# First attention: two of eight query tiles are turned on VectorE and by DMA instead of on TensorE

### Which function is being tuned?

```python
def _L0_attn_ref(X, Wq, bq, Wk, bk, Wv, bv, Wo, bo, gamma, beta, lam):     # X 2x1024x128, 16 heads of d = 64
    Q = jnp.einsum('bse,hec->bhsc', X, Wq) + bq[None, :, None, :]
    K = jnp.einsum('bse,hec->bhsc', X, Wk) + bk[None, :, None, :]
    V = jnp.einsum('bse,hed->bhsd', X, Wv) + bv[None, :, None, :]
    Q1, Q2 = (Q[..., :d], Q[..., d:])
    K1, K2 = (K[..., :d], K[..., d:])
    A1 = jnp.einsum('bhqd,bhkd->bhqk', Q1, K1) * s
    A2 = jnp.einsum('bhqd,bhkd->bhqk', Q2, K2) * s
    P = jax.nn.softmax(A1, axis=-1) - lam * jax.nn.softmax(A2, axis=-1)
    O = jnp.einsum('bhqk,bhkd->bhqd', P, V)
    Ocat = jnp.transpose(O, (0, 2, 1, 3)).reshape(O.shape[0], O.shape[2], -1)
    Y = Ocat @ Wo + bo
    ...

x = L0_attn_X
x = x + _L0_attn_ref(_layernorm(x), ...)      # the stage that the change touches
x = x + _L0_ffn_ref(_layernorm(x), ...)       # shared path and 8 experts
x = x + _L1_attn_ref(_layernorm(x), ...)      # second attention, 16 heads of 8
x = x + _L1_ffn_ref(_layernorm(x), ...)
return x
```

### What does the change do?

Query tiles 0 and 2 of each pass are no longer turned on TensorE. VectorE turns each in blocks of 32 by 32 in one instruction from E1 to a staging buffer (half of t1's memory each), at steps 3 and 5. Four DMAs store the blocks to DRAM, placing each block row at its keys' rows, and two DMAs load the tile from there into PT. PT's layout becomes (block of 32 queries, key piece, query), so that a PV matmul reads its 512 queries as 16 runs of 32, and ScalarE's copies of the other six tiles write that order. PV's eight pieces, two in each of steps 3 to 6 before, are dealt out 3, 1, 3, 1. Since t1 now stages tiles, GpSimd's iota into t1 moves from pass 1 to the end of the last pass. New semaphores: s_bt_ok (blocks turned), s_ptw_dma (stored), s_ptr_dma (loaded).

```diff
@@ -135,9 +135,10 @@
-        PT = [[v.rearrange("p (k q) -> p k q", k=4) for v in pair] for pair in (
+        PT = [[v.rearrange("p (x k q) -> p x k q", x=16, k=4) for v in pair] for pair in (
             (flat(t2), flat(t3)), (flat(va), acc[:, :, :, :].rearrange("p b s t -> p (b s t)")),
             (r16(16384, 4096).bitcast(F32), r16(20480, 4096).bitcast(F32)))]
+        stage = [flat(t1)[:, i * T:i * T + T] for i in range(2)]
         VS = [v.rearrange("p (k c) -> p k c", k=4) for v in (
@@ -157,6 +158,7 @@
         RB = (osb, rcp)
+        ptd = [nc.dram_tensor(f"ptd{i}", [128, T], F32, kind="Internal").ap() for i in range(2)]
         scr = nc.dram_tensor("scr", [2, HF], F32, kind="Internal").ap()
@@ -327,6 +332,13 @@
+        BY_DVE = (0, 2)
+        BY_PE = tuple(i for i in range(8) if i not in BY_DVE)
+        def turned(n, s):
+            return 2 * (len(BY_PE) * n + sum(i < s for i in BY_PE))
         def v_slot(p, b, i):
@@ -445,6 +457,27 @@
+            def store_blocks(n, i):
+                sp.wait_ge(s_bt_ok, 2 * n + i + 1)
+                if n >= 1:
+                    sp.wait_ge(s_ptr_dma[(n - 1) % 2], 64 * ((n - 1) // 2 + 1))
+                for j in range(4):
+                    sp.dma_start(ptd[i].rearrange("(m p) (b c) -> p m b c", m=4, b=4)[:, :, j, :],
+                                 stage[i][32 * j:32 * j + 32, :].rearrange("p (m c) -> p m c", m=4)).then_inc(s_ptw_dma, 16)
+            def load_turned(n, i):
+                sp.wait_ge(s_ptw_dma, 64 * (2 * n + i + 1))
+                if n >= 2:
+                    sp.wait_ge(s_pv_mm, n - 1)
+                elif n == 1:
+                    sp.wait_ge(s_wprep_ev, 6)
+                at = 4 * BY_DVE[i]
+                for k in range(2):
+                    sp.dma_start(PT[2 * n % 3][k][:, at:at + 4, :, :], ptd[i].rearrange(
+                        "p (b k c q) -> p b k c q", b=4, k=2, c=4)[:, :, k, :, :]).then_inc(s_ptr_dma[n % 2], 16)
             def swap_q(m):
@@ -479,7 +512,11 @@
                 if own:
+                    store_blocks(n, 0)
                     spread_r(n, 0)
+                    load_turned(n, 0)
+                    store_blocks(n, 1)
+                    load_turned(n, 1)
@@ -629,9 +666,6 @@
                                 allow_small_or_imprecise_dtypes=True))
-                    pool.wait_ge(s_xt_mm, 4)
-                    P.iota(t1[:, :, :].rearrange("p a b -> p (a b)"), [[1, N]], base=0, channel_multiplier=0,
-                           allow_small_or_imprecise_dtypes=True).then_inc(s_iota_ok, 1)
                 if (n, s) == (1, 5):
@@ -662,12 +696,19 @@
+            def count_tokens():
+                pool.wait_ge(s_ptw_dma, 128 * last0)
+                P.iota(t1[:, :, :].rearrange("p a b -> p (a b)"), [[1, N]], base=0, channel_multiplier=0,
+                       allow_small_or_imprecise_dtypes=True).then_inc(s_iota_ok, 1)
             scale_q(0)
                     prepare(n, s)
+                    if (n, s) == (last0 - 1, 6):
+                        count_tokens()
                     if s == 6 and b == 0 and h + 1 < H0:
@@ -782,7 +823,11 @@
                 if p == 0:
-                    at_least(act, s_tr_mm, 2 * (8 * n + s) - 6)
+                    prev, tile = (n, s - 4) if s >= 4 else (n - 1, s + 4)
+                    if tile in BY_DVE:
+                        act.wait_ge(s_bt_ok, 2 * prev + BY_DVE.index(tile) + 1)
+                    else:
+                        at_least(act, s_tr_mm, turned(prev, tile) + 2)
                 A.activation((E1, E2)[p][s % 4], PS[:, bank:bank + 2, :].rearrange("p a b -> p (a b)"), ACT.Exp,
@@ -790,12 +835,12 @@
                 half = s // 4
-                v = 2 * (8 * n + s) + i
-                act.wait_ge(s_tr_mm, v + 1)
-                if s % 4 == 0 and i == 0:
+                act.wait_ge(s_tr_mm, turned(n, s) + i + 1)
+                if s in (1, 4) and i == 0:
                     at_least(act, s_pv_mm, n - 1 + half)
-                A.activation(PT[(2 * n + half) % 3][i][:, :, (s % 4) * 128:(s % 4) * 128 + 128],
-                             TRB.rearrange("p (k q) -> p k q", k=4), ACT.Copy).then_inc(s_tr_ev, 1)
+                at = s % 4 * 4
+                A.activation(PT[(2 * n + half) % 3][i][:, at:at + 4, :, :].rearrange("p b k q -> p k b q"),
+                             TRB.rearrange("p (k b q) -> p k b q", k=4, b=4), ACT.Copy).then_inc(s_tr_ev, 1)
@@ -830,13 +875,13 @@
                         high_k(n + 1, 0)
-                    if later:
+                    if later and (s + 5) % 8 in BY_PE:
                         keep_t(m, (s + 5) % 8, 0)
                         keep_w(2 * s - 5)
-                    if later:
+                    if later and (s + 5) % 8 in BY_PE:
                         keep_t(m, (s + 5) % 8, 1)
@@ -1133,6 +1178,16 @@
+            def turn_blocks(n, i):
+                dve.wait_ge(s_sub_ok, 8 * n + BY_DVE[i] + 1)
+                if n == 0:
+                    dve.wait_ge(s_xt_mm, 4)
+                else:
+                    dve.wait_ge(s_ptw_dma, 64 * (2 * n + i - 1))
+                V.transpose(stage[i].rearrange("p (m k q) -> p k m q", m=4, k=8),
+                            E1[BY_DVE[i]].rearrange("p (k m q) -> p k m q", m=4, k=8)).then_inc(s_bt_ok, 1)
             def keep_v(v):
@@ -1178,6 +1233,8 @@
                         low_q(n + 1)
+                    if own and s in (3, 5):
+                        turn_blocks(n, s // 2 - 1)
                     if (n, s) == (1, 5):
@@ -1517,11 +1574,13 @@
                     pe.wait_ge(s_v_ev, 4 * (n // 4) + 2 * b + 2)
+                if j == 0:
+                    pe.wait_ge(s_ptr_dma[n % 2], 64 * (n // 2 + 1))
                 if j % 4 == 0:
-                    pe.wait_ge(s_tr_ev, 16 * n + 15 + j // 4)
+                    pe.wait_ge(s_tr_ev, turned(n, 7) + j // 4 + 1)
                 vt = v_slot(h // 2, b, j // 4)[:, j % 4, 64 * (h % 2):64 * (h % 2) + 64]
                 for half in range(2):
-                    mm = MM(MISC[64 * half:64 * half + 64, :], vt, PT[(2 * n + half) % 3][j // 4][:, j % 4, :],
+                    mm = MM(MISC[64 * half:64 * half + 64, :], vt, PT[(2 * n + half) % 3][j // 4][:, :, j % 4, :],
                             start=(j == 0), stop=(j == 7))
@@ -1596,7 +1655,7 @@
-            PIECES = {3: (0, 1), 4: (2, 3), 5: (4, 5), 6: (6, 7)}
+            PIECES = {3: (0, 1, 2), 4: (3,), 5: (4, 5, 6), 6: (7,)}
             for n in range(-1, last0 + 1):
@@ -1672,7 +1731,7 @@
                 pe.wait_ge(s_gm_ok, b + 1)
-                pe.wait_ge(s_tr_ev, 16 * last0)
+                pe.wait_ge(s_tr_ev, turned(last0, 0))
                 pe.wait_ge(s_x2_ok, b + 1)
```

More of the change, by code:

```diff
@@ L199, in two_layers @@
         s_tr_ev = sem("s_tr_ev")
+        s_bt_ok = sem("s_bt_ok")
+        s_ptw_dma = sem("s_ptw_dma")
+        s_ptr_dma = [sem(f"s_ptr_dma{i}") for i in range(2)]
         s_pv_mm = sem("s_pv_mm")
@@ L1508, in turn @@
                     pe.wait_ge(s_sub_ok, 8 * n + s + 1)
-                at_least(pe, s_tr_ev, 2 * (8 * n + s) + i)
+                at_least(pe, s_tr_ev, turned(n, s) + i)
                 for j in range(4):
```

### Where does the old version spend its time?

The page is one execution under the profiler, slowest core; times in us unless marked ns, Lnnn a source line. Parts: engine busy times, 40 slices in busy tenths (PEclk is TensorE's granted clock), DMA queues, the critical chain, the costliest instruction groups (busy, mean ns, idle before and its releaser), DMA issues.

```text
span 1665.8 us, 27976 instructions
## 1 busy us (share of the span) xinstructions
PE 1543.7 (93%) x10479; PEld 641.2 (38%) x10479; DVE 1316.4 (79%) x2043; ACT 1266.0 (76%) x2039; POOL 976.0 (59%) x655
## 2 busy tenths in 40 slices
PE   5899999999999999999999999997575999999985
PEld 2444444444444444444444444434452222222223
DVE  6687887778877787878877788778958989999946
ACT  4788888888888888888888888884531888888872
POOL 2798887888878888788888888782022000111111
PEclk9999999999999999999999999998777999999997
DMA  4010011100111011110111111100001110000001
GB/s 125 20 34 24 22 28 25 37 23 23 28 34 28 24 26 25 34 26 23 29 23 34 28 23 26 26 19 6 1 12 29 27 34 15 16 15 16 15 15 32
DMA packets 51055, 43.67 MB, mean 26 GB/s; under 512 B 26101, under 2 KB 39322, under 8 KB 50922
## 3 DMA queue, kind: packets, MB, share of 16 engines
q1 hardware_dynamic: 50922, 41.90, 10.2%
HBM read 20.27 MB, written 1.31 MB: 13 GB/s over the span
## 4 chain that ended last, share of the span: by engine, by line
PE 76%; issue 9%; DVE 8%; ACT 4%; POOL 2%; DMA 1%; SPq 1%; POOLq 0%; ACTq 0%; DVEq 0%
PE PS L1500 22%; PE PS L1512 17%; PE PS L1524 14%; PE PS L1885 4%; PE PS L1567 4%; PE PS L1548 3%; PE PS L1848 2%; PE PS L1869 2%; PE PS L1584 2%; PE PS L1538 2%; DVE mxp L1406 2%; ACT ering L998 1%; ACT ering L786 1%; PE PS L1898 1%; POOL on L703 1%
## 5 line engine op out<-in xcount | busy, mean ns | idle before, releaser
L1091 DVE TENSOR_REDUCE nmx<-PS 128x1 f32<-128x1024 f32 x512 | 622.0, 1220 | 181.9 <-PE PS L1501 181.6
L606 POOL TENSOR_TENSOR ering<-ering 128x1024 f32<-128x1024 f32 x256 | 604.0, 2359 | 21.3
L786 ACT ACTIVATE ering<-PS,nmx 128x1024 f32<-128x1024 f32 x512 | 570.4, 1114 | 47.2 <-DVE nmx L1091 46.0
L1500 PE MATMUL PS<-region 64*128 64x512 f16 x1536 | 404.9, 381 | 7.2 <-DMA region<-region 5.3
L604 POOL TENSOR_SCALAR ering<-ering,rho 128x1024 f32<-128x1024 f32 x256 | 287.6, 1123 | 203.0 <-DVE rho L1100 200.5
L1501 PE MATMUL PS<-region 64*128 64x512 f16 x1536 | 404.9, 381 | 0.0
L1512 PE MATMUL PS<-ident,ering 128*128 128x128 f32 x2048 | 335.0, 286 | 8.8 <-ACT t L797 6.4
L1406 DVE TENSOR_REDUCE mxp<-PS 128x2 f32<-128x1024 f32 x256 | 304.1, 1221 | 41.7 <-PE PS L1869 38.1
L998 ACT ACTIVATE ering<-PS 128x1024 f32<-128x1024 f32 x256 | 260.4, 1025 | 74.2 <-PE PS L1848 66.6
L1512 PEld LDWEIGHTS PS<-ident,ering 128*128 128x128 f32 x2048 | 215.6, 141 | 260.7 <-issue 222.7
L1500 PEld LDWEIGHTS PS<-region 64*128 64x128 f16 x1536 | 112.6, 94 | 250.4 <-ACT ering L786 73.0
(11 more groups left out here) (289 smaller groups left out, 1800.1 us busy)
## 6 DMA issues: line engine op xcount, KB each, us to landing
region<-region SPq DMA_DIRECT2D x64, 256.0 KB, 3.5
osb<-scr SPq DMA_DIRECT2D x32, 128.0 KB, 3.1
rcp<-scr SPq DMA_DIRECT2D x32, 128.0 KB, 3.1
rcp<-scr SPq DMA_DIRECT2D x64, 64.0 KB, 2.0
region<-region SPq DMA_DIRECT2D x9, 128.0 KB, 2.6
x<-in_L_attn_X SPq DMA_DIRECT2D x4, 256.0 KB, 3.3
wq_raw<-in_L_attn_Wq SPq DMA_DIRECT2D x16, 64.0 KB, 3.2
wk_s<-in_L_attn_Wk SPq DMA_DIRECT2D x16, 64.0 KB, 1.9
```

Source lines behind the costliest of these rows:

```text
L606: P.tensor_tensor(e1, e1, e2, ALU.subtract).then_inc(s_sub_ok, 1)
L786: A.activation((E1, E2)[p][s % 4], PS[:, bank:bank + 2, :].rearrange("p a b -> p (a b)"), ACT.Exp, bias=nmx[:, 2 * s + p:2 * s + p + 1], s ...
L1091: V.tensor_reduce(nmx[:, 2 * s + p:2 * s + p + 1], PS[:, bank:bank + 2, :].rearrange("p a b -> p (a b)"), AX.X, ALU.max, negate=True).then ...
L1500: MM(PS[:, bank, :], top[0:64, ql, q], KT[b][0:64, p, kl, :], start=(j == 0), stop=(j == 2))
```

### How fast was the old version?

| | before |
|---|---|
| time, median of 3 | 1667.67 us |
| the profiled execution: its own time / its span | 1667.55 us / 1665.8 us |
| PE busy, share of the span | 1543.7 us, 93% |
| DVE | 1316.4 us, 79% |
| ACT | 1266.0 us, 76% |
| POOL | 976.0 us, 59% |
| DMA, mean | 26 GB/s |
| the chain that ended last | PE 76%, issue 9%, DVE 8%, ACT 4%, POOL 2% |

### Did it help?

Change in run time: -3.1%.

The changed kernel takes 1616.8 us (median of 4, 1613.79 to 1617.92) against 1667.7 us before, a ratio of 0.969 (95% interval 0.967 to 0.971): 50.9 us less. The forecast was 1606 us, with a range of 1584 to 1648.

What follows compares the result with a forecast made beforehand. The prediction took TensorE to bound the first attention: 2.6 us relief less 0.6 taken back gives 2.0 us in each of 32 passes; 1667.7 - 64 + 2, about 1606 us, 8 times in 10 between 1584 and 1648.

Steps and rivals of the forecast that it cites:

- who sets the pace and who does after: First attention: TensorE sets the pace, busy 34.07 of 34.2 us per pass, and stays last after the change at about 31.6.
- the block transpose's length: VectorE, two added per pass: estimated 1.22 us each, from the reduction of the same 128x1024.
- the relief, called 2.6 us per pass: TensorE in the first attention: 16 of 64 transposes removed per pass, 0.163 us each, 2.6 us per pass.
- the 0.6 us taken back for VectorE: Per pass: VectorE, 93% full, has bursts that the ring of three score pairs passes to TensorE, costing 0.6 us.
- moving four PV pieces only shifts work: PV's deal in the first attention: moving four pieces only shifts work into the steps that lost their transposes.
- The net: First attention: a pass of 32.2 us, a gain of 2.0 us in each of 32 passes, 64 us.
- the count of tokens, among the 2 us of once-only costs: Token count moved to the end of GpSimd's loop, and the drain: some 2 us once, with no row for it.
- the DMA path is hidden: Four stores, two loads per tile take some 10 to 12 us; the later tile is wanted about 19 us after turning.
- The way to slower: Block transpose takes 2.5 us or more, or lengthens GpSimd's subtraction: pass 35 us, kernel about 1693 us; slower 0.10.

### Why the time fell by 51 us, and which steps of the prediction missed

**The cause.** The first attention is paced by TensorE, and the change takes 16 of a pass's 64 transposes from it. The pass falls from 34.37 to 32.53 us, and over some 28 like passes that is 51.5 us, the whole gain. Three runs hold this up. With 12 of the 16 left out and PV's new deal, and nothing else of the change, the pass took 32.87 us and the kernel 1621.6; ScalarE kept all its evictions. With ScalarE's four evictions cut to an eighth of their queries instead (some 1.3 us per pass less of ScalarE), the pass took 34.37 us and the kernel 1665.6, where the kernel before has 34.37 and 1666.2 on the same chip. With PV's deal alone it took 34.18 us and 1660.3, where the kernel before took 1665.1 beside it. So ScalarE's relief bought nothing while TensorE was full, and TensorE's relief makes nearly all of the gain, some 15 of the 51 us only together with the new deal of PV (the product of the turned tiles with V): with two pieces in each step again, the changed kernel took 1631.9 us.

**Right: who sets the pace and who does after.** The prediction took TensorE as last by its 34.07 busy us in 34.2, with the others at 27 to 29. In the changed kernel TensorE is still the busiest (98% of the stage, VectorE 89%), though it now has 0.60 us of idle time in a pass where it had 0.13.

**Right: the block transpose's length.** It was estimated at 1.22 us from a reduction of the same shape; it takes 1.235. The Trainium skill, page "Vector Engine (DVE) Microarchitecture Reference", section 3.8, says that the engine's 32x32 transpose is pipelined to sustain one element per cycle and lane; the trace agrees with a steady rate, as a transpose of 128 elements per lane took 301 ns and one of 1024 took 1235, 1.04 ns for each further element, and a plain maximum over 1024 takes 1216.

**Wrong in size: the relief, called 2.6 us per pass.** It was read as the busy time of the transposes divided by their number, 121.9 us for 748, 0.163 us each. TensorE's busy time per pass fell from 34.24 to 31.93 us, by 2.3. The trace of the kernel before shows where the 0.3 between the two figures is: a row of four transposes is recorded as 0.66 us, but what follows starts 0.59 us after the first of them, because the end of the last one overlaps with it.

```profile
673.70 0.66 PE L1512 MATMUL PS<-ident,ering 128*128 128x128 f32 x4
674.29 0.39 PE L1500 MATMUL PS<-region 64*128 64x512 f16 x1
```

Four such rows make 2.4 us, near the 2.3 that went. Within a row the transposes start some (0.66 - 0.27) / 3 = 0.13 us apart, as one alone takes 272 ns. With three of each four left out (32.87 us against 34.18 with PV's deal alone) a transpose was worth 0.109 us; the one that stays keeps 0.23 to 0.26 us. The Trainium skill, page "TensorE: Matmul & The Clock Gate", Part 4 on the transpose mode, gives about 275 ns for a bf16 transpose in a kernel and lays most of it to the latency of reading SBUF. The 272 ns here, in float32, agree in length.

Of the 2.3 us of work, 1.84 came out as time. The other 0.47 is new idle time of TensorE, up from 0.13 to 0.60 us per pass: its score fills wait 6.0 us in 400 for ScalarE's exponentials, where they had no such wait, and the exponentials wait 39.1 us for VectorE's maxima, where it was 15.6. It comes once per pass, for 0.5 us, in a step that lost its transposes, behind the three PV pieces (before a fill at 640.85 us in the pass shown). What would remove it was not tried. VectorE's transposes are not its cause: with them cut to an eighth of their columns it stayed (6.5 us in 400).

**Wrong in its cause: the 0.6 us taken back for VectorE.** With the transposes cut to an eighth of their columns (1.9 of their 2.47 us per pass gone) the pass was 32.33 us against 32.53, so in the steady state that work cost 0.20 us. The trace of the kernel before shows the room for it: in steps 4 to 6 of the pass's eight VectorE waited 1.49 and 1.70 us at a time for score fills, and both waits are gone in the changed kernel. The prediction used VectorE's average (93% full) where the waits of the very steps could be read. At the start, before the passes are regular, the transposes cost more, so that the run was 11.7 us faster in all, about half of it in steady passes.

**Wrong: "moving four PV pieces only shifts work".** Dealt 2, 2, 2, 2 again over steps 3 to 6, the changed kernel took 33.19 us per pass and 1631.9 us, 15 more; 3, 1, 3, 1 in the kernel before gave 5. TensorE's work is the same either way (31.8 and 31.9 us busy per pass in the changed kernel), but with two pieces in each step its idle time ahead of the score fills was 15.5 us in 400, and 6.2 with the new deal. With three pieces in the steps that lost their transposes TensorE has work while VectorE does its transpose; that this is the reason was not shown step by step, and it does not cover the 5 us in the kernel before, whose cause is open. What the two runs show is that the engines are coupled within the pass, through a ring of three score pairs, and a sum per pass doesn't see that.

**The net, near in part by luck.** 2.6 less 0.6 made 2.0 us per pass, and 1.84 were measured: 2.31 of relief less 0.47 of new idle time. The relief was set 0.3 us too high and the amount taken back 0.13 too high, the latter for a cause that explains only 0.20 of it, so the errors went against each other. By runs, the deal alone gave 0.19 us, the rest of the change with VectorE's transposes cut short 1.85 more, and the whole transposes took back 0.20; these shares depend on the order, as in the changed kernel the deal is worth 0.66. The forecast's 1606 us is 11 us low. Multiplying by 32 passes cost more than the 0.16 us did: the first interval between normalising products fell by only 0.3 us, the second by 1.1, and the last grew from 24.5 to 26.0 us. The profiled executions differ by 53.3 us up to the last normalising product, and 2.7 of these are lost behind it.

**Right in size: the count of tokens, among the 2 us of once-only costs.** GpSimd's count now stands ahead of the last subtraction of the last pass (start, duration):

```profile
1076.58 2.35 POOL L643 TENSOR_TENSOR ering<-ering 128x1024 f32<-128x1024 f32 x1
1078.88 1.84 POOL L701 IOTA t<- 128x2048 f32 x1
1080.70 1.12 POOL L641 TENSOR_SCALAR ering<-ering,rho 128x1024 f32<-128x1024 f32 x1
```

The last tile is late by 1.84 us, and the last interval between passes grew by 1.5 (by 1.9 against the kernel before with PV's deal alone, 24.1 us). Behind the attention the profiled execution is 2.7 us longer (516.6 against 513.9 us from the last normalising product to the end), where the change has no instruction. 2.25 of them lie behind the start of the last long row of matmuls, where both kernels run the same 106 on TensorE. The kernel before and the changed one there:

```profile
1628.23:1665.79 37.56, 19.96 (x106) 14.44 (x106) 25.34 (x70) 5.30 (x8) 7.60 (x6) 0.76 0.12 36
1575.38:1615.19 39.81, 22.16 (x106) 16.21 (x106) 25.35 (x70) 5.31 (x8) 7.60 (x6) 0.69 0.12 34
```

TensorE took 2.2 us longer for the same work at a granted clock of 0.69 instead of 0.76. The three other runs that keep the DMA path and the moved count had 0.76 to 0.78 there and took 35.9 to 38.1 us, so this goes with the one execution rather than with the change.

**Right: the DMA path is hidden,** 9.3 us after the transpose where 10 to 12 were estimated, and some 10 us before PV reads it.

**The way to slower was real, and less steep than feared.** It was said that transposes of 2.5 us on VectorE would bring 35 us per pass and 1693 us. With each done twice, 2.4 us, the pass took 34.24 us and the kernel 1669.3, ratio 1.0022 (1.0010 to 1.0033): all the gain gone, and no more.

### What carries over to other kernels?

Price the work that you take from a saturated engine by the time from its start to the start of what follows, not by its busy time over its count: four transposes were recorded as 0.66 us and held TensorE for 0.59. Then expect less than that sum, as part of it can come back as waits: here 2.3 us of work went and 1.84 us of time. For work that is added to another engine, look up how long that engine waits in those very steps; here, next to waits of 1.49 and 1.70 us, two transposes of 1.24 were nearly free, and doubling them cost 70% of what was added, whatever the average says. When work leaves some steps of a ring, try other deals of what is left over the steps; here one line of dealing was worth 15 of 51 us.

### What did the hardware show that I had not expected?

- A float32 transpose of a 128x128 tile on TensorE, one of four in a row at a granted clock of 1.00, starts some 0.13 us after the one before (worked out above), though it is shown as 272 ns. Leaving out three of each four was worth 0.109 us apiece.
- VectorE's SBUF to SBUF transpose runs in part beside GpSimd's subtraction of SBUF tiles (1.0 and 0.4 us of the two in one pass), and neither became longer: 1235 ns (1232 to 1237 over all 64) and 2360 ns, as before.
- PV's matmuls read their 512 queries in 16 runs of 32, 512 bytes apart, in 605 ns, as they did from one contiguous run; ScalarE's copies that write this order take 599 ns against 598.
- The DMA load went from 26 to 69 GB/s over the whole span and the packets from 51055 to 155504, and an old 256 KB issue still lands in 3.6 us against 3.5.
